# Preparing weights between the steps of the first turn instead of ahead of all turns

## The chip, the cores and the metric

One core of one Trainium2 chip. The metric is the device time of one execution in microseconds (us), as the median of several runs.

## The reference

What is computed, cut to its core: 32 sequences of 128 tokens by 256 features go through a gated cross attention (16 heads, a local window that here reaches 64 tokens to either side) and then through six attention nodes, whose q, k and v first pass through an edge matrix.

```python
for c in range(6):
    nsrc = min(c + 1, 5); snode = c - nsrc
    eq, ek, ev = (lind + nsrc - 1, lind, lind + nsrc // 2)
    q = ew[c, 0] * (nodes[c - 1] @ We[eq] + be[eq])
    k = ew[c, 1] * (nodes[snode] @ We[ek] + be[ek])
    v = ew[c, 2] * (nodes[snode + nsrc // 2] @ We[ev] + be[ev])
    o = mha(q, k, v, Wq[c], Wk[c], Wv[c], Wo[c])     # 8 heads of 32
    nodes[c] = act_w[c] * o + q
    lind += nsrc
# x = x + tanh(g_xattn) * xattn(layernorm(x), ctx)
# x = x + tanh(g_ffn) * layernorm(nodes[5]), with nodes[-1] = layernorm(x)
```

## The kernel before

The 32 sequences are worked off in eight turns (jobs) of two chains of two sequences each, z = 0 and 1. Each engine has a fixed list of steps, ORDERS; the first steps of chain 0 (its cross attention) and some of chain 1 run ahead of the turn, so that the chains are offset. A step is written kind/chain stage, where stage 0 is the cross attention and 1 to 6 are the nodes. Ahead of all steps the 34 weight matrices are prepared in one loop, ITEMS: 18 of them are products We @ Wq, Wk or Wv, made by TensorE from two staged matrices (with the bias as extra columns), the other 16 are only scaled. ScalarE rounds each one to a high part, VectorE makes the rest, and all 30 matrices of the nodes are stored in DRAM, from where the weights of two nodes at a time are loaded again, for every turn. The staging places are four halves of probs_t, and every engine begins its steps when its part of that loop is done.

Of the kernel before, what the change touches and what calls it, by code (L numbers as in the profile page):

```python
# [141 lines left out]
STEPS = {engine: whole(ORDER[engine]) for engine in ORDER}  # L142
# [33 lines left out]
PROJ = [st for st in STEPS["pe"] if st.kind in ("edge",) + SIGNALS["projected"] and st.kind not in ("node_out", "last_out")]  # L176
# [45 lines left out]
def weight_of(st):  # L222


    if st.stage == CROSS:
# [13 lines left out]

def bank_of(st):  # L240

    return BANK[st._replace(kind="edge") if st.kind in ("node_out", "last_out") else st]


def build(nc, a):
    ctx = ExitStack()
    with ctx:
        STAGED = 4

# [92 lines left out]
        stage_in = [sem(f"stage_in{i}") for i in range(STAGED)]  # L342
        w_stored = [sem(f"w_stored{i}") for i in range(IN + OUT)]
# [17 lines left out]
        ITEMS = []  # L361
        for c in range(NODES):
            wire = WIRES[c]
            ITEMS += [(c, WQH, wire["eq"], a["wq"][c]), (c, WK, wire["ek"], a["wk"][c]), (c, WV, wire["ev"], a["wv"][c]),
                      (c, WQ, None, a["we"][wire["eq"]]), (c, WO, None, a["wo"][c])]

        ITEMS[-IN - OUT:-IN - OUT] = [(None, w, None, a["w_cross"][w]) for w in range(4)]
        PRODUCTS = [n for n, item in enumerate(ITEMS) if item[2] is not None]
        CROSS_SCALES = NODES * (IN + OUT)

        def staged(n):

            both = probs_t[n % STAGED // 2][:, n % 2 * 2:n % 2 * 2 + 2].rearrange("p j s q -> p (j s q)")\
                .rearrange("p (i k d) -> p i k d", i=2, k=KT)
            return both[:, 0], both[:, 1]

        def staged_due(n):

            return sum(16 if ITEMS[i][2] is None else 32 for i in range(n % STAGED, n + 1, STAGED))

        def split_of(n):

            c, w = ITEMS[n][:2]
            if c is None:
                return w_cross[:, w]
            if c < 2:
                return w_in[c][:, w] if w < IN else w_out[c][:, w - IN]
            return o_t[1][:] if w == WQ else node_t[1][:, w]

        def item_source(n):  # L390

            if n in PRODUCTS:
                return ps_proj[PRODUCTS.index(n) % PROJ_BANKS][:].rearrange("p (k d) -> p k d", k=KT)
            return staged(n)[1]

        def scale_of(n):
            c, w = ITEMS[n][:2]
            column = CROSS_SCALES + w if c is None else (IN + OUT) * c + w
            return scales[:, column:column + 1]
# [17 lines left out]
        def _(sp):  # L417
# [16 lines left out]
            for n in range(STAGED):  # L434
                stage(n)
            for i, name in enumerate(("bo", "ln_g", "ln_b")):
                sp.dma_start(rows[:, i, :], on_all(a[name], D)).then_inc(consts_in, 16)
            sp.dma_start(b_cross[:], a["b_cross"]).then_inc(consts_in, 16)
# [3 lines left out]
            def keep(n):  # L442

                c, w = ITEMS[n][:2]
                if c is None:
                    return
                place = a["w_in"][c, :, w] if w < IN else a["w_out"][c, :, w - IN]
                sp.wait_ge(prep_rest, n + 1)
                sp.dma_start(place, split_of(n).bitcast(F32)).then_inc(w_stored[w], 16)

            for n in range(STAGED, len(ITEMS)):
                sp.wait_ge(prep_rest, n - STAGED + 1)
                stage(n)
                keep(n - STAGED)
                if n == len(ITEMS) - 2 * STAGED:
                    load_x(0, 0)
                    load_ctx(0, 0)
            for z in range(1, CHAINS):
                load_x(0, z)
                load_ctx(0, z)  # L460
            for n in range(len(ITEMS) - STAGED, len(ITEMS)):
                keep(n)
            for w in range(IN + OUT):
                sp.wait_ge(w_stored[w], 16 * NODES)

            def reload(job, c, w):

                n, job_n = (c + 2, job) if c + 2 < NODES else (c + 2 - NODES, job + 1)
                if job_n == ITERS:
                    return  # L470
                sp.wait_ge(*at("edged" if w == WQ else "projected", LAST_USE[job, (c, w)]))
                place = w_in[n % 2][:, w] if w < IN else w_out[n % 2][:, w - IN]
                kept = a["w_in"][n, :, w] if w < IN else a["w_out"][n, :, w - IN]
                sp.dma_start(place.bitcast(F32), kept).then_inc(w_loaded[w][n % 2], 16)

            def store(z, job):
                sp.wait_ge(result_ready[z], job + 1)
                sp.dma_start(out_v[job, z], result[z][:]).then_inc(stored[z], 16)

            STORE_BEHIND = 12  # L480
            finished = []
            for n, st in enumerate(STEPS["pe"]):
                if st.kind == "v" and st.stage == CROSS and st.job + 1 < ITERS:
                    sp.wait_ge(*at("ctx_split", st._replace(kind="split")))
                    load_ctx(st.job + 1, st.z)
                if st.kind == "cross_out" and st.job + 1 < ITERS:
                    sp.wait_ge(*at("dve_took", st))
                    load_x(st.job + 1, st.z)
                if weight_of(st) and LAST_USE[st.job, weight_of(st)] == st:
                    reload(st.job, *weight_of(st))  # L490
                if st.kind == "turn_back":
                    finished.append((n, st))
                if finished and n == finished[0][0] + STORE_BEHIND:
                    st = finished.pop(0)[1]
                    store(st.z, st.job)
            for n, st in finished:
                store(st.z, st.job)
# [5 lines left out]
        def _(pool):  # L503
# [5 lines left out]
            pool.wait_ge(prep_dve, 1)  # L509
            both = [P, PAIR, D]  # L510

            def step(st):
# [9 lines left out]
                elif st.kind == "normalize" and st.stage == CROSS:  # L522
                    need(*at("normed", st))
# [27 lines left out]
        def _(act):  # L551
# [25 lines left out]
            def step(st):  # L577
                z, c = st.z, st.stage - 1
# [7 lines left out]
                elif st.kind == "q" and st.stage == CROSS:  # L586
                    take(st, b_cross[:, 0], qh_t[z])
# [9 lines left out]

# [4 lines left out]
                elif st.kind == "v":  # L602
                    if st.stage >= 3:
# [27 lines left out]
        def _(dve):  # L631
# [390 lines left out]
```

## Time and profile before

| | |
|---|---|
| time, median of 3 runs | 1698.53 us (1696.15 to 1701.31) |
| the profiled execution: its own time | 1695.64 us |
| the profiled execution: its span | 1693.9 us |
| mean granted TensorE clock, as a share of full speed | 0.962 |
| busy: TensorE | 1506.1 us (89% of the span) |
| busy: VectorE | 1123.2 us (66%) |
| busy: ScalarE | 1088.6 us (64%) |
| busy: GpSimd | 664.9 us (39%) |
| moved by DMA | 165.98 MB, mean 98 GB/s |

The span is what the profile covers, from the first to the last instruction. Busy time is given per engine; engines overlap, so the shares do not add up. PE is TensorE, PEld its weight load, DVE VectorE, ACT ScalarE, POOL GpSimd, SP SyncE.

### The profile page before, as it was taken

What the parts mean: (1) busy time and instruction counts of PE and PEld (TensorE: products, weight loads), DVE (VectorE), ACT (ScalarE), POOL (GpSimd) and SP (SyncE); (2) the same over time, 40 slices, a digit from 0 to 9 for tenths busy, and PEclk for the clock granted to TensorE, in tenths of its full rate; (3) what the DMA queues carried; (4) which work ended last, traced back from release to release, by engine and by line L of the source; (5) the groups of instructions that cost most, each with busy time, mean ns of one, the idle gap of its engine ahead of it and who ended that gap; (6) DMA issues with size and microseconds to landing.
All of it is one profiled execution on the core that took longest, in us unless ns stands there. A gap on an engine that the chain in (4) does not pass through costs nothing.

```text
span 1693.9 us, 44905 instructions
## 1 busy us (share of the span) xinstructions
PE 1506.1 (89%) x17376; PEld 1360.8 (80%) x17376; DVE 1123.2 (66%) x2580; ACT 1088.6 (64%) x4950; POOL 664.9 (39%) x647
## 2 busy tenths in 40 slices
PE   5657999889998999979998999979998899989996
PEld 5556898778987898868987889868987789878985
DVE  2246666776677666776667666776667766676664
ACT  2225677657776667757766577766776667666774
POOL 0013334533445334443445334453345334453333
PEclk8778999999999999999999999999999999999998
DMA  7840343213241233303341133213422142312320
GB/s 275 305 166 8 95 127 98 84 45 117 88 129 51 84 99 113 102 25 104 123 132 51 57 113 112 84 51 95 138 93 78 45 126 88 113 39 86 97 70 14
DMA packets 57731, 165.98 MB, mean 98 GB/s; under 512 B 6704, under 2 KB 15536, under 8 KB 57520
## 3 DMA queue, kind: packets, MB, share of 16 engines
q1 hardware_dynamic: 57520, 163.12, 30.1%
q8 instruction: 139, 2.28, 0.6%
q14 instruction: 72, 0.59, 0.1%
HBM read 143.17 MB, written 19.92 MB: 96 GB/s over the span
## 4 chain that ended last, share of the span: by engine, by line
PE 72%; DVE 11%; ACT 9%; issue 3%; POOL 2%; DMA 2%; SPq 0%; POOLq 0%; ACTq 0%
PE ps_proj L787 21%; PE ps_turn L943 12%; PE ps_proj L793 10%; PE ps_score L933 8%; PE ps_out L960 7%; PE ps_proj L802 6%; ACT probs L613 5%; DVE neg_max L760 3%; PE ps_proj L807 3%; DVE probs_t L768 2%; PE ps_proj L824 2%; PE ps_score L923 2%; DVE normed_x L736 2%; DMA probs_t<-wq_dram 1%; ACT qh_t L573 1%
## 5 line engine op out<-in xcount | busy, mean ns | idle before, releaser
L613 ACT ACTIVATE probs<-ps_score,neg_max 128x128 f32<-128x128 f32 x2048 | 723.4, 398 | 247.4 <-DVE neg_max L760 245.7
L543 POOL TENSOR_TENSOR probs<-probs,inv_sum 128x512 f32<-128x512 f32 x512 | 532.0, 1042 | 882.6 <-DVE inv_sum L765 882.3
L613 ACT ACTIVATION_READ_ACCUMULATOR probs<-ps_score,neg_max 128x1 f32 x2048 | 487.7, 238 | 0.0
L768 DVE COPY probs_t<-ps_turn 128x512 f32<-128x512 f32 x512 | 349.5, 683 | 178.6 <-PE ps_turn L943 177.5
L760 DVE TENSOR_REDUCE neg_max<-ps_score 128x4 f32<-128x512 f32 x512 | 337.0, 679 | 101.9 <-PE ps_score L933 101.9
L943 PE MATMUL ps_turn<-ident,probs 128*128 128x128 f32 x2048 | 325.6, 282 | 76.0 <-DVE probs_t L768 38.5
L943 PEld LDWEIGHTS ps_turn<-ident,probs 128*128 128x128 f32 x2048 | 230.8, 143 | 119.0 <-POOL probs L543 95.4
L787 PE MATMUL ps_proj<-node_t,w_in 128*128 128x256 f32 x1536 | 227.2, 290 | 18.7 <-ACT node_t L573 15.9
L787 PEld LDWEIGHTS ps_proj<-node_t,w_in 128*128 128x128 f32 x1536 | 195.6, 189 | 30.6 <-issue 22.5
L933 PEld LDWEIGHTS ps_score<-k_t,qh_t 32*128 32x128 f32 x4096 | 132.4, 194 | 38.7 <-issue 38.7
L933 PE MATMUL ps_score<-k_t,qh_t 32*128 32x128 f32 x4096 | 156.5, 291 | 7.0 <-ACT qh_t L573 7.0
L765 DVE RECIPROCAL inv_sum<-row_sum 128x4 f32<-128x4 f32 x512 | 87.6, 172 | 74.7 <-ACT probs L613 71.5
L573 ACT ACTIVATE qh_t<-ps_proj,b_node 128x256 f32<-128x256 f32 x224 | 97.5, 505 | 52.4 <-PE ps_proj L793 51.6
L622 ACT ACTIVATE o_t<-ps_out,b_node 128x256 fp32r<-128x256 f32 x192 | 83.4, 506 | 69.2 <-PE ps_out L960 69.2
L793 PE MATMUL ps_proj<-node_t,w_in 128*128 128x256 f32 x768 | 123.2, 282 | 0.0
L787 PE MATMUL ps_proj<-node_t,w_out 128*128 128x256 f32 x768 | 116.9, 295 | 0.0
L787 PE MATMUL ps_proj<-o_t,w_out 128*128 128x256 f32 x768 | 112.7, 289 | 0.0
L802 PE MATMUL ps_proj<-w_in,node_t 128*128 128x256 f32 x768 | 112.3, 288 | 0.0
L787 PEld LDWEIGHTS ps_proj<-node_t,w_out 128*128 128x128 f32 x768 | 97.9, 190 | 14.0 <-issue 13.1
L960 PE MATMUL ps_out<-probs_t,v_row 128*32 128x128 f32 x3072 | 104.6, 277 | 0.8 <-DVE probs_t L768 0.8
L793 PEld LDWEIGHTS ps_proj<-node_t,w_in 128*128 128x128 f32 x768 | 105.1, 188 | 0.0
L573 ACT ACTIVATE node_t<-ps_proj,b_node 128x256 fp32r<-128x256 f32 x160 | 67.5, 477 | 49.8 <-PE ps_proj L793 49.8
(100 smaller groups left out, 1888.5 us busy)
## 6 DMA issues: line engine op xcount, KB each, us to landing
w_in<-w_in_dram SPq DMA_DIRECT2D x138, 512.0 KB, 4.0
w_out<-w_out_dram SPq DMA_DIRECT2D x92, 512.0 KB, 4.3
w_in_dram<-node_t SPq DMA_DIRECT2D x12, 512.0 KB, 4.2
probs_t<-we_t_dram SPq DMA_DIRECT2D x18, 256.0 KB, 4.2
x_in<-x_dram SPq DMA_DIRECT2D x16, 256.0 KB, 2.8
ctx_t<-ctx_t_dram SPq DMA_DIRECT2D x16, 256.0 KB, 3.8
out_dram<-result SPq DMA_DIRECT2D x16, 256.0 KB, 2.2
w_in_dram<-w_in SPq DMA_DIRECT2D x6, 512.0 KB, 5.2
```

The source lines that it names most:

```text
L543: nc.gpsimd.tensor_tensor(p, p, bcast(inv_sum[:, u % 4, :], G, SEQ), ALU.mult).then_inc(signal["scaled"], 1)
L573: last = nc.scalar.activation(out[:, h, :], ps[:, h * TOK:(h + 1) * TOK], ACT.Identity, bias=bias[:, h:h + 1])
L613: last = nc.scalar.activation(probs[:, u % PROBS, i, :], ps_score[j][:, i * SEQ:(i + 1) * SEQ], ACT.Exp, bias=neg_max[:, u % 4, i:i + 1], ...
L760: nc.vector.tensor_reduce(neg_max[:, u % 4, :], ps_score[j][:].rearrange("p (i k) -> p i k", i=G), AX_X, ALU.max, negate=True).then_inc(si ...
L765: nc.vector.reciprocal(inv_sum[:, u % 4, :], row_sum[:, u % 4, :]).then_inc(signal["inv_ready"], 1)
L768: nc.vector.tensor_copy(probs_t[z][:, st.part].rearrange("p i q -> p (i q)"), ps_turn[number(st) % TURN_BANKS][:]).then_inc(signal["pt_rea ...
L787: nc.tensor.matmul(ps[:, half * TOK:(half + 1) * TOK], w[:, i, k, half * P:(half + 1) * P], src[:, HIGH, k, :], start=(start and half == 0 ...
L793: last = nc.tensor.matmul(ps[:, half * TOK:(half + 1) * TOK], w[:, HIGH, k, half * P:(half + 1) * P], src[:, REST, k, :], start=False, sto ...
L802: nc.tensor.matmul(ps[:, b * D:(b + 1) * D], src[:, HIGH, k, b * SEQ:(b + 1) * SEQ], w[:, i, k, :], start=(b == 0 and n == 0), stop=False, ...
L933: last = nc.tensor.matmul(ps_score[j][:, i * SEQ:(i + 1) * SEQ], qh_t[z][rows_j, half, own_seq], k_t[z][rows_j, e, half, own_seq], start=( ...
L943: last = nc.tensor.transpose(ps_turn[u % TURN_BANKS][:, i * P:(i + 1) * P], probs[:, u % PROBS, i, :], ident[:])
L960: last = nc.tensor.matmul(ps_out[32 * j:32 * j + 32, i * SEQ:(i + 1) * SEQ], v, probs_t[z][:, G * e + j, i, :], start=(e == 0), stop=(e == ...
```

## The change

The loop of preparation is taken apart: each of its pieces becomes a step "prep" that is put into the engines' lists at the places of PREP_AT, counted in steps from the start of the list. The cross weights come first, then those of the nodes in the order of use. A product is now made in two halves of 128 rows each, 36 in all, which take turns in the two ps_proj banks with the other projections. Staging places are result, v_row, probs_t of chain 1 and, after the first cross attention of a chain, the upper half of its probs_t. The weights of job 0 are split straight into w_in and w_out and used from there, so that job 0 loads none again; they are stored for the later jobs, and the order of stagings (s), stores (k) and the other transfers (m) is that of SP_STEPS.

```diff
...
-STEPS = {engine: whole(ORDER[engine]) for engine in ORDER}
+
+ITEMS = [(None, w, None) for w in range(4)]
+for c in range(NODES):
+    ITEMS += [(c, WQH, WIRES[c]["eq"]), (c, WK, WIRES[c]["ek"]), (c, WV, WIRES[c]["ev"]), (c, WQ, None), (c, WO, None)]
+
+PARTS = [(n, h) for n, item in enumerate(ITEMS) for h in (range(KT) if item[2] is not None else (None,))]
+LAST_PART = {n: i for i, (n, h) in enumerate(PARTS)}
+PRODUCTS = [i for i, (n, h) in enumerate(PARTS) if h is not None]
+
+
+PLACE = [n % 7 for n in range(14)] + [7, 8, 0, 9, 10] * 4
+PLACES = max(PLACE) + 1
+
+
+PREP_AT = {
+    "pe": """
+        0 0 3 8 13 16 16 18 18 18 19 19 45 45 46 46 62 64 64 64 64 64 77 77 87 87 88 88 99 99 111 111 112 112 112
+        114
+    """,
+    "dve": """
+        2 2 2 2 4 4 8 20 33 33 33 33 33 34 34 34 35 35 35 35 84 84 84 84 111 111 111 111 111 111 111 111 129 129 144
+        144 144 144 145 145 160 160 176 176 176 176 177 177 177 186 204 208
+    """,
+    "act": """
+        0 0 0 0 0 0 2 8 13 13 13 13 13 14 14 14 15 15 15 15 33 33 34 34 48 49 49 49 49 49 49 49 57 57 64 64 64 64 64
+        64 73 73 83 83 83 83 83 83 83 86 96 99
+    """,
+    "pool": "",
+}
+
+SP_STEPS = "".join("""
+    ssmssssmskskskkkkkssskkkmssmskskskksksskskskksksskskskkskskkkmkmmkmmmmmmmmmmmmmmmmmmmmmmmmmmmmmmmmmmmmmmmmm
+""".split())
+
+
+def with_weights(engine, steps):
+
+
+    parts = {"pe": PRODUCTS, "pool": []}.get(engine, range(len(PARTS)))
+    at = [int(n) for n in PREP_AT[engine].split()] or [0] * len(parts)
+    out, n = [], 0
+    for part, place in zip(parts, at):
+        out += steps[n:place] + [Step("prep", None, None, part, 0)]
+        n = place
+    return out + steps[n:]
+
+
+def last_at(place):
+
+    return max(n for n in range(len(ITEMS)) if PLACE[n] == place)
+
+
+STEPS = {engine: with_weights(engine, whole(ORDER[engine])) for engine in ORDER}
...
+PROJ = [st for st in STEPS["pe"] if st.kind in ("edge", "prep") + SIGNALS["projected"] and st.kind not in ("node_out", "last_out")]
...
+def transfers():
+
+
+    out, finished = [], []
+    for n, st in enumerate(STEPS["pe"]):
+        if st.kind == "v" and st.stage == CROSS and st.job + 1 < ITERS:
+            out.append(st._replace(kind="fetch_ctx"))
+        if st.kind == "cross_out" and st.job + 1 < ITERS:
+            out.append(st._replace(kind="fetch_x"))
+        if weight_of(st) and LAST_USE[st.job, weight_of(st)] == st:
+            c, w = weight_of(st)
+            if st.job + (c + 2) // NODES not in (0, ITERS):
+                out.append(Step("reload", c, w, None, st.job))
+        if st.kind == "turn_back":
+            finished.append((n + STORE_BEHIND, st))
+        if finished and n == finished[0][0]:
+            out.append(finished.pop(0)[1]._replace(kind="store"))
+    return out + [st._replace(kind="store") for n, st in finished]
+
+
+STORE_BEHIND, FIRST_STAGED = 12, 5
+STEPS["sp"] = transfers()
+
+
+def with_staging(steps):
+
+    kinds = {"s": iter([Step("stage", None, None, n, 0) for n in range(FIRST_STAGED, len(ITEMS))]),
+             "k": iter([Step("keep", None, None, n, 0) for n in range(4, len(ITEMS))]), "m": iter(steps)}
+    return [next(kinds[token]) for token in SP_STEPS] + [st for kind in "skm" for st in kinds[kind]]
+
+
+STEPS["sp"] = with_staging(STEPS["sp"])
...
         def staged(n):

-            both = probs_t[n % STAGED // 2][:, n % 2 * 2:n % 2 * 2 + 2].rearrange("p j s q -> p (j s q)")\
-                .rearrange("p (i k d) -> p i k d", i=2, k=KT)
+            i = PLACE[n]
+            if i == 0:
+                return result[0][:], result[1][:]
+            if i < 3:
+                return v_row[i - 1][:, 0], v_row[i - 1][:, 1]
+            z, j = (1, 2 * (i - 3)) if i < 7 else ((i - 7) // 2, G + 2 * ((i - 7) % 2))
+            both = probs_t[z][:, j:j + 2].rearrange("p j s q -> p (j s q)")                .rearrange("p (i k d) -> p i k d", i=2, k=KT)
             return both[:, 0], both[:, 1]

         def staged_due(n):

-            return sum(16 if ITEMS[i][2] is None else 32 for i in range(n % STAGED, n + 1, STAGED))
+            return sum(16 if ITEMS[i][2] is None else 32 for i in range(n + 1) if PLACE[i] == PLACE[n])

         def split_of(n):

-            c, w = ITEMS[n][:2]
+            c, w, _ = ITEMS[n]
             if c is None:
                 return w_cross[:, w]
-            if c < 2:
-                return w_in[c][:, w] if w < IN else w_out[c][:, w - IN]
-            return o_t[1][:] if w == WQ else node_t[1][:, w]
-
-        def item_source(n):
-
-            if n in PRODUCTS:
-                return ps_proj[PRODUCTS.index(n) % PROJ_BANKS][:].rearrange("p (k d) -> p k d", k=KT)
-            return staged(n)[1]
+            return w_in[c % 2][:, w] if w < IN else w_out[c % 2][:, w - IN]
+
+        def part_of(i):
+
+
+            n, h = PARTS[i]
+            if h is None:
+                return staged(n)[1], split_of(n)
+            return ps_proj[bank_of(Step("prep", None, None, i, 0))][:, 0:D], split_of(n)[:, :, h]
...
             def stage(n):
-                _, _, e, matrix = ITEMS[n]
-                if e is not None:
-                    sp.dma_start(staged(n)[0], a["we_t"][e]).then_inc(stage_in[n % STAGED], 16)
-                sp.dma_start(staged(n)[1], matrix).then_inc(stage_in[n % STAGED], 16)
-
-            sp.dma_start(be_col[:], a["be_col"]).then_inc(biases_in, 16)
+                had = [i for i in range(n) if PLACE[i] == PLACE[n]]
+                if had:
+                    free = LAST_PART[had[-1]]
+                    if free in PRODUCTS:
+                        sp.wait_ge(prep_pe, PRODUCTS.index(free) + 1)
+                    else:
+                        sp.wait_ge(prep_rest, free + 1)
+                if PLACE[n] >= 7:
+                    sp.wait_ge(*at("mixed", Step("mix", (PLACE[n] - 7) // 2, CROSS, 0, 0)))
+                if ITEMS[n][2] is not None:
+                    sp.dma_start(staged(n)[0], a["we_t"][ITEMS[n][2]]).then_inc(stage_in[PLACE[n]], 16)
+                sp.dma_start(staged(n)[1], matrix_of(n)).then_inc(stage_in[PLACE[n]], 16)
...
+                elif st.kind == "keep":
+                    c, w, _ = ITEMS[st.part]
+                    sp.wait_ge(prep_rest, LAST_PART[st.part] + 1)
+                    sp.dma_start(kept(c, w), split_of(st.part).bitcast(F32)).then_inc(w_stored[w][c % 2], 16)
...
+                elif st.kind == "reload":
+                    c, w = st.z, st.stage
+                    sp.wait_ge(*at("edged" if w == WQ else "projected", LAST_USE[job, (c, w)]))
+                    if job == 0:
+                        sp.wait_ge(w_stored[w][c % 2], 16 * NODES // 2)
+                    place = w_in[c % 2][:, w] if w < IN else w_out[c % 2][:, w - IN]
+                    sp.dma_start(place.bitcast(F32), kept((c + 2) % NODES, w)).then_inc(w_loaded[w][c % 2], 16)
...
+            sp.dma_start(be_col[:], a["be_col"]).then_inc(biases_in, 16)
+            load_ctx(0, 0)
+            stage(0)
+            load_x(0, 0)
+            stage(1)
+            stage(2)
             sp.dma_start(ident[:], a["ident"]).then_inc(consts_in, 16)
             sp.dma_start(band_f[:], a["band"]).then_inc(consts_in, 16)
             sp.dma_start(own[:], a["own"]).then_inc(consts_in, 16)
-            def keep(n):
-
-                c, w = ITEMS[n][:2]
-                if c is None:
-                    return
-                place = a["w_in"][c, :, w] if w < IN else a["w_out"][c, :, w - IN]
-                sp.wait_ge(prep_rest, n + 1)
-                sp.dma_start(place, split_of(n).bitcast(F32)).then_inc(w_stored[w], 16)
-
-            for n in range(STAGED, len(ITEMS)):
-                sp.wait_ge(prep_rest, n - STAGED + 1)
+            sp.dma_start(b_cross[:], a["b_cross"]).then_inc(consts_in, 16)
+            for i, name in enumerate(("bo", "ln_g", "ln_b")):
+                sp.dma_start(rows[:, i, :], on_all(a[name], D)).then_inc(consts_in, 16)
+            for n in range(3, FIRST_STAGED):
                 stage(n)
-                keep(n - STAGED)
-                if n == len(ITEMS) - 2 * STAGED:
-                    load_x(0, 0)
-                    load_ctx(0, 0)
             for z in range(1, CHAINS):
+                load_ctx(0, z)
...
-            for n, (c, w, e, _) in enumerate(ITEMS):
-
-                if n in PRODUCTS:
-                    act.wait_ge(prep_pe, PRODUCTS.index(n) + 1)
-                    nc.scalar.activation(b_node[:, c, w], ps_score[PRODUCTS.index(n) % 2][:, 0:KT], ACT.Copy,
-                                         scale=scale_of(n))
+
+            def prepare(i):
+
+                n, h = PARTS[i]
+                c, w, _ = ITEMS[n]
+                source, split = part_of(i)
+                if c is not None and c >= 2:
+                    need(*at("edged" if w == WQ else "projected", LAST_USE[0, (c - 2, w)]))
+                    need(w_stored[w][c % 2], 16 * (c // 2))
+                if h is None:
+                    need(stage_in[PLACE[n]], staged_due(n))
                 else:
-                    act.wait_ge(stage_in[n % STAGED], staged_due(n))
-                if c is not None and c > 2:
-                    act.wait_ge(w_stored[w], 16 * c)
-                nc.scalar.activation(split_of(n)[:, HIGH], item_source(n), ACT.Copy,
-                                     scale=scale_of(n)).then_inc(prep_high, 1)
+                    need(prep_pe, PRODUCTS.index(i) + 1)
+                if h == 0:
+                    bias = ps_proj[bank_of(Step("prep", None, None, i, 0))][:, D:D + KT]
+                    nc.scalar.activation(b_node[:, c, w], bias, ACT.Copy, scale=scale_of(n))
+                nc.scalar.activation(split[:, HIGH], source, ACT.Copy, scale=scale_of(n)).then_inc(prep_high, 1)
...
-            for n in range(len(ITEMS)):
-                if n == IN + OUT:
-
-                    dve.wait_ge(consts_in, 7 * 16)
-                    nc.vector.tensor_copy(ident_r[:], ident[:])
-                    nc.vector.tensor_copy(band_r[:],
-                                          band_f[:].rearrange("p (o k) -> p o k", o=1).to_broadcast([P, G, P]))
-                    nc.vector.tensor_scalar(rows[:, 0, :], rows[:, 0, :], gates[:, 0:1], None, ALU.mult)
-                    nc.vector.tensor_scalar(rows[:, 1:3, :], rows[:, 1:3, :], gates[:, 1:2], None, ALU.mult)
-                    nc.vector.tensor_scalar(b_cross[:, 0], b_cross[:, 0], A_DH ** -0.5, None, ALU.mult)\
-                        .then_inc(prep_dve, 1)
-
-                dve.wait_ge(prep_high, n + 1)
+            dve.wait_ge(consts_in, 7 * 16)
+            nc.vector.tensor_copy(ident_r[:], ident[:])
+            nc.vector.tensor_copy(band_r[:], band_f[:].rearrange("p (o k) -> p o k", o=1).to_broadcast([P, G, P]))
+            nc.vector.tensor_scalar(rows[:, 0, :], rows[:, 0, :], gates[:, 0:1], None, ALU.mult)
+            nc.vector.tensor_scalar(rows[:, 1:3, :], rows[:, 1:3, :], gates[:, 1:2], None, ALU.mult)
+            nc.vector.tensor_scalar(b_cross[:, 0], b_cross[:, 0], A_DH ** -0.5, None, ALU.mult).then_inc(prep_dve, 1)
+
+            def prepare(i):
+
+                source, split = part_of(i)
+                need(prep_high, i + 1)
                 nc.vector.scalar_tensor_tensor(
-                    out=split_of(n)[:, REST], in0=item_source(n), scalar=scale_of(n),
-                    in1=split_of(n)[:, HIGH].bitcast(F32), op0=ALU.mult, op1=ALU.subtract).then_inc(prep_rest, 1)
...
+                    out=split[:, REST], in0=source, scalar=scale_of(PARTS[i][0]), in1=split[:, HIGH].bitcast(F32),
+                    op0=ALU.mult, op1=ALU.subtract).then_inc(prep_rest, 1)
...
-            pe.wait_ge(biases_in, 16)
-            for m, n in enumerate(PRODUCTS):
-                e = ITEMS[n][2]
-                pe.wait_ge(stage_in[n % STAGED], staged_due(n))
-                if m >= PROJ_BANKS:
-                    pe.wait_ge(prep_rest, PRODUCTS[m - PROJ_BANKS] + 1)
+            def prepare(ps, i):
+
+                n, h = PARTS[i]
+                need(stage_in[PLACE[n]], staged_due(n))
                 lhs, rhs = staged(n)
-                for h in range(KT):
-                    for k in range(KT):
-                        nc.tensor.matmul(ps_score[m % 2][:, h:h + 1], rhs[:, k, h * P:(h + 1) * P],
-                                         be_col[:, e, k:k + 1], start=(k == 0), stop=(k == KT - 1))
-                for h in range(KT):
-                    for k in range(KT):
-                        last = nc.tensor.matmul(ps_proj[m % PROJ_BANKS][:, h * D:(h + 1) * D], lhs[:, k, h * P:(h + 1) * P],
-                                                rhs[:, k, :], start=(k == 0), stop=(k == KT - 1))
+                for k in range(KT):
+                    last = nc.tensor.matmul(ps[:, 0:D], lhs[:, k, h * P:(h + 1) * P], rhs[:, k, :],
+                                            start=(k == 0), stop=(k == KT - 1))
+                if h == 0:
+                    need(biases_in, 16)
+                    for half in range(KT):
+                        for k in range(KT):
+                            last = nc.tensor.matmul(ps[:, D + half:D + half + 1], rhs[:, k, half * P:(half + 1) * P],
+                                                    be_col[:, ITEMS[n][2], k:k + 1], start=(k == 0), stop=(k == KT - 1))
                 last.then_inc(prep_pe, 1)
-            pe.wait_ge(prep_rest, PRODUCTS[-1] + 1)
-            pe.wait_ge(prep_dve, 1)
-            pe.wait_ge(zeroed, 3)
...
                 c, w = weight_of(st)
-                need(w_loaded[w][c % 2], 16 * (st.job * NODES // 2 + c // 2))
+                if st.job == 0:
+                    need(prep_rest, LAST_PART[4 + (IN + OUT) * c + w] + 1)
+                else:
+                    need(w_loaded[w][c % 2], 16 * ((st.job - 1) * NODES // 2 + c // 2 + 1))
...
-            pe.wait_ge(prep_rest, len(ITEMS))
-            for w in range(IN + OUT):
-                pe.wait_ge(w_stored[w], 16 * NODES)
...
```

## Rows read from the trace of the kernel before

**Rows 1.** Chain of waits, 0 to 110 us: start us, length us, what.

```profile
12.81 0.94 PE ps_score L820 x8
13.75 1.83 PE ps_proj L824 x8
...
107.50 0.66 DVE stats L719 x2
...
109.58 1.34 DVE normed_x L736
```

**Rows 2.** Busy by window: length, PE, PEld, DVE, ACT, POOL, clock, DMA share, GB/s.

```profile
120.00:140.00 20.00, 13.76 (x127) 11.30 (x123) 13.18 (x29) 12.96 (x69) 9.49 (x9) 0.90 0.00 1
140.00:180.00 40.00, 32.15 (x387) 27.40 (x387) 27.82 (x64) 22.19 (x108) 13.80 (x14) 0.92 0.05 15
...
220.00:260.00 40.00, 38.97 (x483) 36.65 (x483) 27.67 (x66) 29.48 (x131) 16.59 (x16) 1.00 0.44 133
```

**Rows 3.** Groups by line, 0 to 106 us: busy, mean ns; idle before.

```profile
L662 DVE SCALAR_TENSOR_TENSOR node_t<-ps_proj,scales,node_t 128x512 fp32r<-128x512 f32 x12 | 9.0, 751 | 49.1 <-ACT node_t L566 49.1
```

More of the change, by code:

```diff
@@ L174 @@
         for n, st in enumerate(st for st in STEPS[MAKER[name]] if st.kind in kinds)}
-PROJ = [st for st in STEPS["pe"] if st.kind in ("edge",) + SIGNALS["projected"] and st.kind not in ("node_out", "last_out")]
+PROJ = [st for st in STEPS["pe"] if st.kind in ("edge", "prep") + SIGNALS["projected"] and st.kind not in ("node_out", "last_out")]
 BANK = {st: n % PROJ_BANKS for n, st in enumerate(PROJ)}
@@ L222, in weight_of @@
 def weight_of(st):
-    if st.stage == CROSS:
+    if st.stage == CROSS or st.kind == "prep":
         return None
@@ L247, in build @@
     with ctx:
-        STAGED = 4
         def sb(name, shape, dt=F32):
@@ L341, in build @@
         biases_in = sem("biases_in")
-        stage_in = [sem(f"stage_in{i}") for i in range(STAGED)]
-        w_stored = [sem(f"w_stored{i}") for i in range(IN + OUT)]
+        stage_in = [sem(f"stage_in{i}") for i in range(PLACES)]
+        w_stored = [[sem(f"w_stored{w}_{i}") for i in range(2)] for w in range(IN + OUT)]
         w_loaded = [[sem(f"w_loaded{w}_{i}") for i in range(2)] for w in range(IN + OUT)]
@@ L357, in build @@
         out_v = a["out"].rearrange("(i z b) t d -> i z t b d", z=CHAINS, b=PAIR)
[L361 to L368, printed above, removed]
@@ L369, in build, with matrix_of @@
-        CROSS_SCALES = NODES * (IN + OUT)
-        def staged(n):
-            both = probs_t[n % STAGED // 2][:, n % 2 * 2:n % 2 * 2 + 2].rearrange("p j s q -> p (j s q)")\
-                .rearrange("p (i k d) -> p i k d", i=2, k=KT)
+        CROSS_SCALES = NODES * (IN + OUT)
+        def matrix_of(n):
+            c, w, e = ITEMS[n]
+            if c is None:
+                return a["w_cross"][w]
+            return a["we"][WIRES[c]["eq"]] if w == WQ else a[{WQH: "wq", WK: "wk", WV: "wv", WO: "wo"}[w]][c]
@@ new lines, in stage, with kept, step @@
+                if PLACE[n] >= 7:
[3 more added lines that the diff above has]
+                sp.dma_start(staged(n)[1], matrix_of(n)).then_inc(stage_in[PLACE[n]], 16)
+            def kept(c, w):
+                return a["w_in"][c, :, w] if w < IN else a["w_out"][c, :, w - IN]
+            def step(st):
+                z, job = st.z, st.job
+                if st.kind == "stage":
+                    stage(st.part)
+                elif st.kind == "keep":
+                    c, w, _ = ITEMS[st.part]
+                    sp.wait_ge(prep_rest, LAST_PART[st.part] + 1)
+                    sp.dma_start(kept(c, w), split_of(st.part).bitcast(F32)).then_inc(w_stored[w][c % 2], 16)
+                elif st.kind == "fetch_ctx":
+                    sp.wait_ge(*at("ctx_split", st._replace(kind="split")))
+                    load_ctx(job + 1, z)
+                elif st.kind == "fetch_x":
+                    sp.wait_ge(*at("dve_took", st._replace(kind="cross_out")))
+                    load_x(job + 1, z)
+                elif st.kind == "reload":
[5 more added lines that the diff above has]
+                    sp.dma_start(place.bitcast(F32), kept((c + 2) % NODES, w)).then_inc(w_loaded[w][c % 2], 16)
+                elif st.kind == "store":
+                    sp.wait_ge(result_ready[z], job + 1)
+                    sp.dma_start(out_v[job, z], result[z][:]).then_inc(stored[z], 16)
@@ L433, in _ @@
             sp.dma_start(scalars[:, 4 * NODES:4 * NODES + 2], on_all(a["gates"], 2)).then_inc(scalars_in, 16)
[L434 to L438, printed above, removed]
+            sp.dma_start(be_col[:], a["be_col"]).then_inc(biases_in, 16)
[4 more added lines that the diff above has]
+            stage(2)
             sp.dma_start(ident[:], a["ident"]).then_inc(consts_in, 16)
@@ L441, in _ @@
             sp.dma_start(own[:], a["own"]).then_inc(consts_in, 16)
-            def keep(n):
-                c, w = ITEMS[n][:2]
-                if c is None:
-                    return
-                place = a["w_in"][c, :, w] if w < IN else a["w_out"][c, :, w - IN]
-                sp.wait_ge(prep_rest, n + 1)
-                sp.dma_start(place, split_of(n).bitcast(F32)).then_inc(w_stored[w], 16)
-            for n in range(STAGED, len(ITEMS)):
-                sp.wait_ge(prep_rest, n - STAGED + 1)
+            sp.dma_start(b_cross[:], a["b_cross"]).then_inc(consts_in, 16)
@@ L453, in _ @@
+            for i, name in enumerate(("bo", "ln_g", "ln_b")):
+                sp.dma_start(rows[:, i, :], on_all(a[name], D)).then_inc(consts_in, 16)
+            for n in range(3, FIRST_STAGED):
                 stage(n)
-                keep(n - STAGED)
-                if n == len(ITEMS) - 2 * STAGED:
-                    load_x(0, 0)
-                    load_ctx(0, 0)
             for z in range(1, CHAINS):
+                load_ctx(0, z)
                 load_x(0, z)
-                load_ctx(0, z)
@@ L461, in _ @@
-            for n in range(len(ITEMS) - STAGED, len(ITEMS)):
-                keep(n)
-            for w in range(IN + OUT):
[L464 to L495, printed above, removed]
@@ L496, in _ @@
-            for n, st in finished:
-                store(st.z, st.job)
+            for st in STEPS["sp"]:
+                step(st)
             for z in range(CHAINS):
@@ L508, in _ @@
             pool.wait_ge(zeroed, 3)
-            pool.wait_ge(prep_dve, 1)
             both = [P, PAIR, D]
@@ L522, in step @@
                 elif st.kind == "normalize" and st.stage == CROSS:
+                    need(prep_dve, 1)
                     need(*at("normed", st))
@@ L555, in _ @@
             act.wait_ge(scales_ready, 1)
-            for n, (c, w, e, _) in enumerate(ITEMS):
-                if n in PRODUCTS:
-                    act.wait_ge(prep_pe, PRODUCTS.index(n) + 1)
-                    nc.scalar.activation(b_node[:, c, w], ps_score[PRODUCTS.index(n) % 2][:, 0:KT], ACT.Copy,
-                                         scale=scale_of(n))
-                else:
-                    act.wait_ge(stage_in[n % STAGED], staged_due(n))
-                if c is not None and c > 2:
-                    act.wait_ge(w_stored[w], 16 * c)
-                nc.scalar.activation(split_of(n)[:, HIGH], item_source(n), ACT.Copy,
-                                     scale=scale_of(n)).then_inc(prep_high, 1)
+            def prepare(i):
+                n, h = PARTS[i]
+                c, w, _ = ITEMS[n]
+                source, split = part_of(i)
[4 more added lines that the diff above has]
+                    need(stage_in[PLACE[n]], staged_due(n))
+                else:
+                    need(prep_pe, PRODUCTS.index(i) + 1)
[3 more added lines that the diff above has]
+                nc.scalar.activation(split[:, HIGH], source, ACT.Copy, scale=scale_of(n)).then_inc(prep_high, 1)
             def take(st, bias, out):
@@ L577, in step @@
             def step(st):
+                if st.kind == "prep":
+                    prepare(st.part)
+                    return
                 z, c = st.z, st.stage - 1
@@ L586, in step @@
                 elif st.kind == "q" and st.stage == CROSS:
+                    need(prep_dve, 1)
                     take(st, b_cross[:, 0], qh_t[z])
@@ L596, in step @@
                 elif st.kind == "v" and st.stage == CROSS:
+                    need(zeroed, 3)
                     src = ps[:].rearrange("p (g e d) -> p g e d", e=2, d=A_DH)
@@ L602, in step @@
                 elif st.kind == "v":
+                    if (st.stage, st.job) == (1, 0):
+                        need(prep_rest, LAST_PART[last_at(z + 1)] + 1)
                     if st.stage >= 3:
@@ L676, in step @@
             def step(st):
+                if st.kind == "prep":
+                    prepare(st.part)
+                    return
                 z, c = st.z, st.stage - 1
@@ L733, in step @@
                         need(stored[z], 16 * st.job)
+                        need(prep_rest, len(PARTS))
                     need(*at("rstd_ready", Step("moments", z, st.stage, 0, st.job)))
@@ L767, in step @@
                     need(*at("turned_p", st))
+                    if st.stage == CROSS and st.job == 1:
+                        need(prep_rest, len(PARTS))
+                    if st.stage == CROSS and z == 1 and st.job == 0:
+                        need(prep_rest, LAST_PART[max(last_at(i) for i in range(3, 7))] + 1)
                     nc.vector.tensor_copy(probs_t[z][:, st.part].rearrange("p i q -> p (i q)"),
@@ L841, in bank_for @@
                     had = PROJ[n - PROJ_BANKS]
-                    if had.kind == "turn_back":
+                    if had.kind == "prep":
+                        need(prep_rest, had.part + 1)
+                    elif had.kind == "turn_back":
                         need(*at("normed", had._replace(kind="normalize")))
@@ L867, in weight @@
                 c, w = weight_of(st)
-                need(w_loaded[w][c % 2], 16 * (st.job * NODES // 2 + c // 2))
+                if st.job == 0:
+                    need(prep_rest, LAST_PART[4 + (IN + OUT) * c + w] + 1)
+                else:
+                    need(w_loaded[w][c % 2], 16 * ((st.job - 1) * NODES // 2 + c // 2 + 1))
                 return w_in[c % 2][:, w] if w < IN else w_out[c % 2][:, w - IN]
             def step(st):
-                z, c = st.z, st.stage - 1
-                if st in PROJ:
+                z, c = st.z, None if st.kind == "prep" else st.stage - 1
+                if st in BANK:
                     ps = bank_for(st)
-                if st.kind == "turn":
+                if st.kind == "prep":
+                    prepare(ps, st.part)
+                elif st.kind == "turn":
+                    need(prep_dve, 1)
                     need(*at("normed", Step("normalize", z, st.stage, 0, st.job)))
@@ L889, in step @@
                 elif st.kind == "keys":
+                    need(prep_rest, LAST_PART[AK] + 1)
                     project(ps, w_cross[:, AK], *context_of(st)).then_inc(signal["projected"], 1)
@@ L894, in step @@
                 elif st.kind == "v" and st.stage == CROSS:
+                    need(prep_rest, LAST_PART[AV] + 1)
                     project_rows(ps, w_cross[:, AV], *context_of(st)).then_inc(signal["projected"], 1)
@@ L899, in step @@
                 elif st.kind == "q":
+                    need(prep_rest, LAST_PART[AQ] + 1)
                     turned = Step("turn", z, 0, 0, st.job)
@@ L907, in step @@
                 elif st.kind == "cross_out":
+                    need(prep_rest, LAST_PART[AO] + 1)
                     project_rows(ps, w_cross[:, AO], *mixed_of(st, CROSS)).then_inc(signal["projected"], 1)
@@ L919, in step @@
                     if st.stage == CROSS:
+                        need(prep_dve, 1)
                         need(*at("act_took", Step("q", z, CROSS, 0, st.job)))
@@ L963, in step @@
                     last.then_inc(signal["mixed"], 1)
-            pe.wait_ge(prep_rest, len(ITEMS))
-            for w in range(IN + OUT):
-                pe.wait_ge(w_stored[w], 16 * NODES)
             for st in STEPS["pe"]:
```

## The prediction

> The kernel before spends its first 107 us on weights alone. Each of the 18 products waits for its staged pair of matrices, TensorE runs bias and product matmuls, ScalarE and VectorE split the result, and only then is the staging place free; the first statistics of x start at 107.50 us and its normalisation at 109.58 us [rows 1]. The turns that follow are bound by TensorE: 38.97 us busy of 40 us between 220 and 260 us [rows 2].
>
> The change starts x and the context at once. I expect the first normalisation near 18 us, an estimate: sixteen small transfers issued one after another, the constants landing among the last of them, then VectorE's constants and the statistics. That takes about 91 us off the path to the end.
>
> What comes back is the preparation itself, now inside the first turn. TensorE has the same 18 products to do, each 0.94 + 1.83 = 2.77 us at full clock [rows 1], 50 us in all. A third of them (12 of 36 halves) stand among the steps that run ahead for chain 0, where TensorE is idle much of the time: 13.76 us busy of 20 us between 120 and 140 us, 32.15 of 40 us up to 180 us [rows 2]. Those I count as nearly free. The other 24 halves stand where TensorE is almost full, and cost 24 x 1.385 = 33 us. ScalarE and VectorE make one pass over each of the 34 matrices, on VectorE 0.75 us each [rows 3], some 25 us apiece; both have slack there, but their order is fixed, and delays to softmax steps may cost another 8 us. Later turns keep their reloads and do not change. Sum: 1698.5 - 91 + 33 + 8 = 1648 us.
>
> The strongest way to end slower: in the first turn every engine waits in order for a matrix that comes late, because staging, splitting, storing and the next staging of a place form one chain through the same queue; if each of 34 matrices stalled the turn by 3 us, 102 us would come back on top of the 33, and the time would be about 1742 us.
>
> I predict 1648 us, with a range from 1629 to 1670 us; the chance of faster by over 0.3% is 0.93, of within 0.3% 0.03, of slower by over 0.3% 0.04.

## The result and the profile after

The changed kernel takes 1654.12 us (median of 4 runs, 1652.38 to 1655.57), the kernel before 1697.34 us in the same comparison (median of 4, 1688.29 to 1701.31); the ratio is 0.9748, 95% interval 0.9723 to 0.9774. That is 43.2 us less, against 50 forecast, and inside the range. The profiled execution took 1653.04 us, its span is 1651.0 us, and its mean granted clock is 0.978 of full speed (0.962 before).

Three landmarks can be found in both traces: the first normalisation of x, the first matmul that mixes the values of the cross attention (ps_out, chain 0), and VectorE's first write of result, at the end of turn 1. They cut the execution into four stretches: the prologue, the run-up, the rest of the first turn, and the seven turns behind it. First the kernel before, by windows: length, then busy time (and instructions) of PE, PEld, DVE, ACT, POOL, then the granted clock, the DMA share and GB/s.

```profile
0.00:109.58 109.58, 67.45 (x288) 57.55 (x288) 28.74 (x60) 26.91 (x54) 2.83 (x9) 0.79 0.78 280
109.58:142.26 32.68, 22.75 (x188) 19.45 (x192) 20.75 (x44) 14.40 (x72) 13.94 (x13) 0.81 0.09 29
142.26:313.60 171.34, 157.85 (x1913) 143.69 (x1914) 118.19 (x273) 118.14 (x539) 66.19 (x65) 0.99 0.30 92
313.60:1688.00 1374.40, 1258.04 (x14992) 1140.11 (x14991) 954.95 (x2204) 929.18 (x4285) 579.43 (x560) 0.98 0.28 86
```

The same four stretches of the changed kernel:

```profile
0.00:21.25 21.25, 4.80 (x15) 4.22 (x16) 7.95 (x31) 5.00 (x8) 4.38 (x9) 1.00 0.72 204
21.25:58.82 37.57, 32.73 (x254) 27.59 (x256) 24.56 (x55) 20.64 (x88) 12.85 (x12) 1.00 0.45 164
58.82:270.30 211.48, 195.29 (x2122) 175.24 (x2122) 138.89 (x311) 137.98 (x587) 66.66 (x65) 0.98 0.36 125
270.30:1645.10 1374.80, 1258.12 (x14992) 1140.41 (x14991) 954.95 (x2204) 929.26 (x4285) 579.33 (x560) 0.98 0.28 86
```

The lengths are the whole account. The prologue is 88.3 us shorter (109.58 to 21.25), the run-up 4.9 us longer (32.68 to 37.57), the rest of the first turn 40.1 us longer (171.34 to 211.48), and the seven turns behind it the same (1374.40 and 1374.80). In the rest of the first turn, where the last row of [rows 2] had TensorE nearly full, its busy time rose by 37.4 us, its idle time by 2.7. The second stretch answers to the other rows there: TensorE idle 9.9 us before, 4.8 us after.

The start of the changed kernel, by its chain of waits, answers to the normalisation in [rows 1]: the constants landed at 14.38 us, and VectorE made four passes over the cross weights ahead of the normalisation.

```profile
7.85 6.53 DMA rows<-ln_b_dram
...
16.10 0.66 DVE stats L810 x2
...
17.25 3.66 DVE w_cross L750 x4
20.91 0.34 DVE ctx_s L774
21.25 1.59 DVE normed_x L828 x2
```

The products of the preparation, which stood alone in [rows 1], now stand between other matmuls. The chain at 127 to 136 us shows them: a product is PE L913 and its bias L919, the split passes are L651 and L750; VectorE's pass, 0.75 us a matrix in [rows 3], is 0.49 us a half here.

```profile
127.26 0.95 PE ps_proj L883 x8
128.22 0.48 PE ps_proj L889 x4
128.70 2.06 PE ps_proj L913 x8
130.75 0.80 PE ps_proj L919 x8
...
131.90 0.37 ACT w_in L651
...
132.30 0.49 DVE w_in L750
...
132.84 1.13 PE ps_proj L913 x4
```

What TensorE waited for in the third stretch, 58.82 to 270.3 us (us in total, times, longest), is nearly what it waited for before. New are two lines on split passes: 0.7 us in which a product (L913) waits for a projection bank that a split still holds, and 1.2 us in which the k projection of node 3 waits for its own weight, split just ahead of it. No line names a DMA.

```profile
PE ps_turn L1048 <- POOL probs L622: 4.6, 5, 2.6
PE ps_proj L979 <- DVE normed_x L828: 2.5, 2, 1.8
PE ps_turn L1048 <- DVE probs_t L864: 1.8, 2, 0.9
PE ps_proj L883 <- ACT node_t L657: 1.8, 3, 0.6
PE ps_proj L883 <- DVE w_in L750: 1.2, 1, 1.2
...
PE ps_proj L913 <- DVE w_in L750: 0.7, 2, 0.3
```

### The profile page after: what moved, and what is told of

Read it like the earlier page. It is cut to its first block, busy times and chain, and to the rows that moved or that the text cites. A ratio compares the mean times of both kernels' runs of the same rounds, so it can differ in the third digit from the quotient of the medians.

```text
span 1651.0 us, 44941 instructions
## 1 busy us (share of the span) xinstructions
PE 1490.9 (90%) x17376; PEld 1347.5 (82%) x17376; DVE 1126.9 (68%) x2598; ACT 1092.9 (66%) x4968; POOL 665.7 (40%) x647
## 4 chain that ended last, share of the span: by engine, by line
PE 73%; DVE 11%; ACT 9%; issue 4%; POOL 2%; DMA 0%; SPq 0%; POOLq 0%; ACTq 0%; DVEq 0%
PE ps_proj L883 21%; PE ps_turn L1048 12%; PE ps_proj L889 10%; PE ps_score L1038 9%; PE ps_out L1065 7%; PE ps_proj L898 6%; ACT probs L703 5%; DVE neg_max L852 3%; PE ps_proj L903 3%; DVE probs_t L864 3%; PE ps_score L1028 2%; PE ps_proj L913 2%; DVE normed_x L828 1%; ACT qh_t L657 1%; ACT node_t L657 1%
## 5 line engine op out<-in xcount | busy, mean ns | idle before, releaser
L786 DVE SCALAR_TENSOR_TENSOR node_t<-ps_proj,b_node,node_t 128x256 fp32r<-128x256 f32 x160 | 69.8, 478 | 44.6 <-ACT node_t L657 44.6
```

## The experiments

All are set against the changed kernel's 1654.12 us unless another is named. Theory A: the first turn gives back TensorE's own matmul time. Its main rival B: it gives back waiting, for the split passes of ScalarE and VectorE and for staging.

### Half of every product

```diff
-                for k in range(KT):
+                for k in range(1):
                     last = nc.tensor.matmul(ps[:, 0:D], lhs[:, k, h * P:(h + 1) * P], rhs[:, k, :],
-                                            start=(k == 0), stop=(k == KT - 1))
+                                            start=True, stop=True)
...
-                        for k in range(KT):
+                        for k in range(1):
```

> The changed kernel with TensorE's share of the preparation halved: each product and each bias column sums over one of the two halves of its 256 rows only, so half of every weight product is left out; all waits, passes and transfers stay. Theory A (what the preparation gives back in the first turn is TensorE's own matmul time, 26 halves at about 1.4 us among steps where TensorE is nearly full): about 18 us less there and 1 to 3 us less in the run-up, so 1632 to 1637 us. Rival B (what comes back is waiting: the split passes of ScalarE and VectorE and late staging hold up the softmax steps, whatever TensorE does): within 5 us of 1654 us.

Measured: 1641.14 us (1640.12 to 1642.33), 13.0 us less; against the kernel before 0.9664, interval 0.9637 to 0.9691. The windows of its run-up and of the rest of its first turn:

```profile
21.60:58.80 37.20, 30.06 (x220) 25.55 (x222) 24.43 (x55) 19.96 (x87) 12.85 (x12) 0.91 0.44 155
58.80:257.00 198.20, 178.76 (x2018) 159.60 (x2018) 137.67 (x312) 137.12 (x588) 66.76 (x65) 0.98 0.39 135
```

Between the two forecasts. TensorE's busy time fell by 16.5 us (195.29 to 178.76), but its idle time rose from 16.2 to 19.4: with shorter products the split passes are no longer covered, and TensorE's waits for them rose from 0.7 + 1.2 us to 2.6 + 1.6 us:

```profile
PE ps_proj L913 <- DVE w_in L750: 2.6, 3, 1.2
...
PE ps_proj L883 <- DVE w_in L750: 1.6, 2, 1.2
```

The run-up did not shorten (37.57 and 37.20), at a lower clock.

### Every product twice

```diff
-                for k in range(KT):
+                for k in list(range(KT)) * 2:
...
-                        for k in range(KT):
+                        for k in list(range(KT)) * 2:
```

> The changed kernel with every product and bias matmul of the preparation made twice, results unchanged. Theory A (behind the run-up TensorE has no room): the 26 halves there cost their time again in full, 36 to 41 us by what they cost in the change, and the 10 in the run-up up to 5 us, so 1690 to 1700 us. Rival B (TensorE's matmuls partly run while the turn waits for something else, as the halved ones, which gave back only 13 us, might say): under 28 us more, below 1682 us.

Measured: 1696.95 us (1695.69 to 1698.57), 42.8 us more, level with the kernel before (0.9993, interval 0.998 to 1.0006). Its run-up and the rest of its first turn:

```profile
20.80:71.80 51.00, 48.01 (x333) 41.87 (x333) 25.00 (x56) 21.38 (x90) 12.85 (x12) 0.97 0.34 123
71.80:315.10 243.30, 227.77 (x2330) 206.58 (x2330) 138.67 (x311) 138.19 (x587) 66.69 (x65) 0.99 0.32 108
```

The total is theory A's, the shares are not. The run-up grew by 13.4 us where 5 at most were expected: the first set of products had used its idle time up (TensorE idle 4.8 us in the change, 3.0 here). The rest grew by 31.8 us, with 32.5 us more busy time and no more idle time; no product there waits for a bank any more.

### Every split pass twice

ScalarE's extra pass writes the place of the rest, which VectorE overwrites; VectorE's extra pass writes a spare tile.

```diff
+                if c is not None:
+                    nc.scalar.activation(split[:, REST], source, ACT.Copy, scale=scale_of(n))
                 nc.scalar.activation(split[:, HIGH], source, ACT.Copy, scale=scale_of(n)).then_inc(prep_high, 1)
...
+                if PARTS[i][0] >= 4:
+                    need(prep_rest, i)
+                    nc.vector.scalar_tensor_tensor(
+                        out=spare[:] if PARTS[i][1] is None else spare[:, 0], in0=source, scalar=scale_of(PARTS[i][0]),
+                        in1=split[:, HIGH].bitcast(F32), op0=ALU.mult, op1=ALU.subtract)
```

> The changed kernel with each split pass of the 30 node matrices made twice, on ScalarE and on VectorE, about 22 us more busy time on each in the first turn, results unchanged. Theory A (both have slack there, TensorE sets the pace): under 8 us more, 1654 to 1662 us. Rival B (their ordered passes set the pace of the first turn): 20 us more or above, 1674 us and up.

Measured: 1679.54 us (1677.58 to 1680.70), 25.4 us more: rival B's number. The rest of its first turn, by its window and by what TensorE waited for there:

```profile
62.00:296.90 234.90, 205.83 (x2122) 183.50 (x2122) 157.51 (x350) 153.19 (x624) 66.34 (x65) 0.93 0.33 114
```

```profile
PE ps_proj L921 <- DVE w_in L758: 7.9, 6, 3.1
PE ps_turn L1056 <- POOL probs L623: 7.3, 6, 5.1
PE ps_turn L1056 <- DVE probs_t L872: 3.8, 3, 2.0
PE ps_proj L891 <- DVE w_in L758: 2.6, 2, 1.9
```

It is 23.4 us longer than in the change: 12.9 us of it TensorE idle, 10.5 us more busy time for the same 2122 records, the granted clock being 0.93 for 0.98. A product's waits for a bank rose from 0.7 to 7.9 us, waits for softmax results (probs and probs_t) by 4.7 us, other waits for a split by 1.4 us. The chain shows the first of these, around 134 to 136 us; spare (L755) and L653 are the extra passes, and TensorE's next product waits for the bank behind them.

```profile
134.30 0.37 ACT w_in L653
134.67 0.37 ACT w_in L654
135.06 0.48 DVE spare L755
135.55 0.41 DVE w_in L758
...
136.00 1.14 PE ps_proj L921 x4
```

So a second pass is not covered. It says nothing yet of the first; that took a run which takes the first one away.

### Split passes nearly left out

For nodes 2 to 5 only 4 of 256 columns are split, so most of those weights keep the values of nodes 0 and 1.

```diff
+                short = slice(0, 4) if c is not None and c >= 2 else slice(0, D)
-                nc.scalar.activation(split[:, HIGH], source, ACT.Copy, scale=scale_of(n)).then_inc(prep_high, 1)
+                nc.scalar.activation(split[:, HIGH, ..., short], source[..., short], ACT.Copy,
+                                     scale=scale_of(n)).then_inc(prep_high, 1)
...
-                    out=split[:, REST], in0=source, scalar=scale_of(PARTS[i][0]), in1=split[:, HIGH].bitcast(F32),
-                    op0=ALU.mult, op1=ALU.subtract).then_inc(prep_rest, 1)
+                    out=split[:, REST, ..., short], in0=source[..., short], scalar=scale_of(PARTS[i][0]),
+                    in1=split[:, HIGH, ..., short].bitcast(F32), op0=ALU.mult, op1=ALU.subtract).then_inc(prep_rest, 1)
```

> The changed kernel with the split passes of ScalarE and VectorE for the 20 matrices of nodes 2 to 5 cut to 4 of 256 columns, so that most of those weights keep the values of nodes 0 and 1; products, waits and transfers stay. All 20 lie in the first turn behind the run-up. Theory A (what the first turn gives back is TensorE's own time; a single split pass is just covered): the bank waits and the little idle time beside them go, 0 to 5 us less, 1649 to 1654 us. Rival B (the passes themselves lengthen the turn, as the doubled ones did): 10 us less or more, 1644 us or below.

Measured: 1650.45 us (1649.00 to 1651.79), 3.7 us less. The rest of its first turn:

```profile
59.00:266.60 207.60, 192.80 (x2122) 174.13 (x2122) 128.43 (x311) 129.65 (x587) 66.28 (x65) 0.99 0.37 127
```

VectorE has 10.5 us less to do there and ScalarE 8.3 us, and the stretch is 3.9 us shorter: 1.4 us less TensorE idle time, 2.5 us less busy time for the same 2122 records. The difference of the two medians is small, but the four runs of this kernel all lie below the four of the change (1652.38 to 1655.57). As the change stands, its split passes there cost about 4 us of the 40; rival B falls as the main cause.

### The first two nodes prepared ahead of all steps

```diff
+AHEAD_ITEMS = 4 + 2 * (IN + OUT)
+for engine in ("pe", "dve", "act"):
+    parts = PRODUCTS if engine == "pe" else range(len(PARTS))
+    PREP_AT[engine] = " ".join("0" if PARTS[i][0] < AHEAD_ITEMS else n for i, n in zip(parts, PREP_AT[engine].split()))
```

In SP_STEPS the first nine stagings moved to the front.

> The changed kernel with the cross weights and those of the first two nodes (14 of 34 matrices, 12 of 36 product halves) prepared ahead of all steps, the rest between the steps as in the change. Theory A (the run-up had idle time on TensorE that the 12 halves fill, so there they cost about 5 us, and ahead of everything they cost the whole chain of staging, product and split, near 3 us a matrix as in the kernel before): the first normalisation 25 to 31 us later, the run-up up to 5 us shorter, 1674 to 1685 us. Rival C (work among the first steps lengthens the run-up by as much as it would cost ahead of it): within 6 us of 1654 us.

Measured: 1670.02 us (1668.31 to 1671.45), 15.9 us more, less than A's range and outside C's. The first three stretches of its profiled execution, which was the slowest of the four:

```profile
0.00:45.80 45.80, 22.91 (x96) 19.00 (x96) 15.56 (x46) 13.43 (x28) 2.84 (x9) 0.97 0.49 150
45.80:80.60 34.80, 24.83 (x188) 21.25 (x189) 20.81 (x44) 14.44 (x72) 13.97 (x13) 0.75 0.32 121
80.60:289.40 208.80, 193.05 (x2106) 173.31 (x2106) 135.82 (x305) 136.30 (x583) 66.75 (x65) 0.98 0.36 123
```

The start is 24.6 us later, the run-up 2.8 us shorter and the rest 2.7 us shorter (two halves that stand there in the change moved ahead too). So the same matrices cost 24.6 us ahead and about 5.5 us between the steps.

### Half of every product, in the kernel before

The same cut in the prologue of the kernel before.

```diff
-                    for k in range(KT):
+                    for k in range(1):
                         nc.tensor.matmul(ps_score[m % 2][:, h:h + 1], rhs[:, k, h * P:(h + 1) * P],
-                                         be_col[:, e, k:k + 1], start=(k == 0), stop=(k == KT - 1))
+                                         be_col[:, e, k:k + 1], start=True, stop=True)
```

and likewise for the products.

> The kernel before with TensorE's share of the preparation halved in the same way (half of every weight product left out). Theory A (the removed prologue was TensorE work at a lower granted clock with gaps of staging between, so about half of it falls with the matmuls): 20 to 28 us less, 1669 to 1677 us. Rival D (the prologue was bound by staging and stores through one queue): under 8 us less, 1689 us or above.

Measured: 1681.71 us (1680.80 to 1683.22); against the kernel before 0.9901, interval 0.9878 to 0.9925, so 17 us less: between the two forecasts. Its prologue and run-up:

```profile
0.00:91.80 91.80, 47.91 (x144) 36.38 (x144) 28.71 (x60) 26.81 (x54) 2.88 (x9) 0.60 0.90 331
91.80:128.10 36.30, 24.90 (x188) 21.33 (x190) 20.74 (x44) 14.44 (x72) 13.96 (x13) 0.74 0.10 34
```

Half of the matmul records are gone, but the prologue lost only 17.8 us: the granted clock fell from 0.79 to 0.60, so the rest took 47.91 us where half of 67.45 is 33.7, and the DMA share rose from 0.78 to 0.90. The run-up behind it is 3.6 us longer. Neither theory alone fits.

## Why the prediction held

The forecast was 1648 us, from three terms: 91 us off the path at the start, 33 us back as product matmuls in the full part of the first turn, 8 us back as delay from the split passes. The measured time is 1654.12 us, against 1697.34 us for the kernel before.

The main cause of the 43 us is that the first normalisation of x starts at 21.25 us instead of 109.58 us, 88.3 us earlier, while the first turn behind it takes 45.0 us longer (249.0 us instead of 204.0 us, from there to VectorE's first write of the result). The later turns differ by 0.4 us. Of the 45.0 us, 4.9 lie in the run-up, the stretch from the first normalisation to the first matmul that mixes values of the cross attention, and 40.1 behind it; 37.4 of those are TensorE's own busy time, 2.7 its idle time. The rest of the explanation is why these two numbers have the sizes they have.

**The start, 91 us forecast, 88.3 measured.** The normalisation was put at 18 us. The constants landed at 14.38 us, as the estimate had it, but four passes of VectorE over the cross weights, 3.66 us, stand between the statistics and the normalisation and were not in the sum.

**The product matmuls, 33 us forecast, 37.4 us measured.** The mechanism was right. In the stretch behind the run-up TensorE's busy time rose from 157.85 to 195.29 us; with every product made twice the stretch grew by another 31.8 us and the kernel by 42.8 us, to 1696.95 us, level with the kernel before. The miss is mostly a count: each of the 18 products is made in two halves, and 26 of the 36 stand behind the run-up, not 24, so at the forecast 1.385 us each it would have been 36.

**The split passes, "both have slack there", 8 us forecast.** The forecast took ScalarE and VectorE to have room for rounding each weight and making its rest, and added 8 us for delays. That size was taken from no row, and behind the run-up about 4 us is what it is: with the passes of nodes 2 to 5 cut to 4 of 256 columns the kernel took 1650.45 us, 3.7 us less. That everything beside the product matmuls comes to 7.6 us (4.9 in the run-up, 2.7 of idle time behind it), close to the 8, is luck: the 4.9 were forecast as nothing. The reason given holds for one set of passes only. ScalarE and VectorE are busy for two thirds of the stretch (138 of 211 us), and still a second set of passes on both cost 25.4 us: in the stretch 12.9 us more TensorE idle time, and 10.5 us more busy time for the same records at a granted clock of 0.93 for 0.98. So the busy share does not tell the slack; the handover counts as well: a half product stays in one of two projection banks until ScalarE has rounded it and VectorE has made the rest, and TensorE's next projection but one needs that bank. One pass each is just covered by the matmuls between, with 0.7 us of waits for a bank; with two it was 7.9 us, the largest part of the added idle time, beside 4.7 us more waits for softmax results. And when the products were halved, TensorE's busy time behind the run-up fell by 16.5 us but the stretch only by 13.3, mainly because the waits for splits rose from 1.9 to 4.2 us.

The Trainium skill, Perfetto Trace Analysis, section "Matmuls", says that independent matmul groups should rotate through different PSUM banks, so that the evacuation of one overlaps the next group's matmuls. The trace agrees as far as one pass per engine goes (waits for a bank held by a split: 0.7 us in the stretch) and shows the limit of two banks with doubled passes, where these waits took 7.9 us.

**The run-up, "nearly free".** The forecast counted the halves there as nearly free, because TensorE is idle for much of it. It grew by 4.9 us. Eight halves fell in it, not twelve (two ran ahead of the first normalisation, two fell behind the run-up), 11.1 us of work at 1.385 us each. TensorE's busy time there rose by 10.0 us and its idle time fell from 9.9 to 4.8 us, so the gaps took in about half of that work and the other half lengthened the run-up. It is still the cheaper place: the first two nodes' preparation moved ahead of everything made the start 24.6 us later and gave back 2.8 us in the run-up and 2.7 us behind it; the kernel took 1670.02 us. What sets the 4.9 us is open: with half of every product the run-up was as long (37.2 us), so product time alone does not set it, though with every product twice it grew by another 13.4 us; and no run took its split passes away.

**The forecast's way to end slower, engines waiting in order for late matrices.** It did not come: behind the first normalisation no wait of TensorE in the first turn names a transfer. That job 0 no longer loads weights a second time was not tried by itself; TensorE waited for no load in that turn before either.

**Not in the forecast: the clock.** Both kernels run 17,376 matmul records. Before, they are busy for 1506.1 us, after, for 1490.9 us; so of the 42.9 us by which the span fell, 27.7 us are TensorE's idle time and 15.2 us its busy time with as many records. In the prologue and run-up of before the granted clock was 0.79 and 0.81, in those of the changed kernel 1.00. An estimate from the rows puts the 15.2 us down to that: busy time times granted clock, added up to the end of the first turn, is 228 us before and 229 us after.

## What to carry to other kernels

Work moved from a serial prologue into a saturated loop is not free: here it cost mainly its time on the engine that is full (37.4 of 45.0 us), and what was gained is idle time of that engine and, by the estimate above, time at a slow clock. Count it step by step against where that engine is full and where it has gaps; the gaps fill once. An engine that is two thirds busy may still have little slack, if a buffer of the full engine waits on its latency: look at how many buffers there are and how long each is held.

## What the runs showed of the hardware

Halving the prologue's matmuls in the kernel before did not halve their time: the granted clock over the prologue fell from 0.79 to 0.60 of full speed, TensorE being busy 47.91 of 91.8 us instead of 67.45 of 109.6, and the kernel gained 17 us. In the rows that mean lies between the two levels of 1.2 and 2.4 GHz. The Trainium skill, TensorE: Matmul & The Clock Gate, section "What's actually happening", has TensorE at 1.2 GHz when idle and at 2.4 GHz when busy; the run agrees in direction, with a lower mean clock where TensorE waited more. The row of the changed kernel's first 21.25 us does not fit: its clock reads 1.00 with TensorE busy for 4.80 us, though TensorE had not worked before 16.45 us and the first two groups of four product records took about twice the 1.1 us that such a group took later, between other matmuls (1.13 us at 132.84 us).

```profile
16.45 2.07 PE L913 MATMUL ps_proj<-probs_t 128*128 128x256 f32 x4 [16.45 <-DMA probs_t<-wq_dram]
...
19.89 2.05 PE L913 MATMUL ps_proj<-probs_t 128*128 128x256 f32 x4
```
